# Sparse attention: the ranking of two units interleaved on VectorE, with a ring of eight buffers

### Which function is being tuned?

```python
scores = jnp.einsum('bhqd,bhkd->bhqk', q, k) / np.sqrt(hd).astype(np.float32)
vals, idx = jax.lax.top_k(scores, FACTOR)          # FACTOR = 16, rows of s = 1024
sparse = jnp.zeros_like(flat_scores).at[rows, idx.reshape(-1, FACTOR)].set(vals.reshape(-1, FACTOR)).reshape(scores.shape)
attn = jax.nn.softmax(sparse, axis=-1)
out = jnp.einsum('bhqk,bhkd->bhqd', attn, v)
```

### What does the change do?

The steps of two neighbouring units are interleaved on VectorE. The order in a tick is now: first maximum of unit k, second maximum of k-1, negation and replacement of k, mask of k-1, division. The copy that the replacement writes gets two buffers. For a dense unit the maximum moves to the place of the replacement. The ring grows from 5 to 8 buffers; the exponential, the turning, the outputs, the division and the store are two ticks later than before.

```diff
--- before.py
+++ after.py
@@ -464,7 +464,7 @@
         WIDE = P // GROUP
         SLOTS = 2 * PARTS
         KQ = SLOTS * HD0
-        R, RT = 5, 10
+        R, RT = 8, 10
         Q_PART = (0, 0, 1, 1, 0, 2)
         K_PART = (0, 1, 0, 1, 2, 0)
         q = s.sb("q", [KQ, HEADS0, SEQ], BF16)
@@ -474,7 +474,7 @@
         kc = s.sb("kc", [P, SEQ])
         vc = s.sb("vc", [P, QT, HD1])
         sb = s.sb("sb", [P, R, SEQ])
-        cut = s.sb("cut", [P, SEQ])
+        cut = s.sb("cut", [P, 2, SEQ])
         w = s.sb("w", [P, R, SEQ])
         wT = s.sb("wT", [P, RT, SEQ])
         m8 = s.sb("m8", [P, R, TOPK])
@@ -543,6 +543,9 @@
         def sparse_no(bi, r, k):
             return (bi * ROUNDS + r) * (2 * HEADS0) + k // BLKU * GROUP + k % BLKU
 
+        def order(k):
+            return (k // BLKU * GROUP + k % BLKU) % 2
+
         @b.sync
         def _(e):
             e.wait_ge(pad, 1)
@@ -665,7 +668,7 @@
                         m = e.transpose(pT[:, j, g * P:(g + 1) * P], oT[:, j, g * P:(g + 1) * P], ident[:])
                 m.then_inc(back, 1)
 
-            long_ticks(e, BATCH, ROUNDS, U, [(0, scores), (5, turn), (8, outputs1), (7, outputs0), (9, turn_back)])
+            long_ticks(e, BATCH, ROUNDS, U, [(0, scores), (7, turn), (10, outputs1), (9, outputs0), (11, turn_back)])
 
         @b.scalar
         def _(e):
@@ -724,7 +727,7 @@
                     e.dma_start(scr[f"o{j}"].rearrange("(t p) d -> p t d", p=P)[:, bass.ds(t, 1), :],
                                 o[j][:, u // TU].unsqueeze(1)).then_inc(stored[u // TU], 16)
 
-            long_ticks(e, BATCH, ROUNDS, U, [(0, copy), (4, exp), (5, copy_turned), (8, outputs_out), (12, store)])
+            long_ticks(e, BATCH, ROUNDS, U, [(0, copy), (6, exp), (7, copy_turned), (10, outputs_out), (14, store)])
             for j in range(2):
                 e.wait_ge(stored[j], 32 * (BATCH * ROUNDS + 1))
 
@@ -733,14 +736,13 @@
             e.sem_inc(dmask, R)
             e.sem_inc(o_ok, 2)
 
-            def largest(bi, r, u, phase):
+            def first_eight(bi, r, u, phase):
+                if dense(u):
+                    return
                 n, z = unit(bi, r, u), u % R
                 e.wait_ge(copied, n + 1 + 2)
                 e.sem_inc(passed, 1)
-                if dense(u):
-                    e.reduce_max(m8[:, z, 0:1], sb[:, z, :], AX_X).then_inc(thr_ok, 1)
-                else:
-                    e.max(m8[:, z, 0:8], sb[:, z, :]).then_inc(dve, 1)
+                e.max(m8[:, z, 0:8], sb[:, z, :]).then_inc(dve, 1)
 
             def mask(bi, r, u, phase):
                 n, z = unit(bi, r, u), u % R
@@ -754,18 +756,25 @@
                     e.scalar_tensor_tensor(w[:, z, 0:CUT], sb[:, z, 0:CUT], m8[:, z, TOPK - 1:TOPK],
                                            sb[:, z, 0:CUT], ALU.is_ge, ALU.mult).then_inc(dmask, 1)
 
-            def next_largest(bi, r, u, phase):
+            def without(bi, r, u, phase):
+                n, z = unit(bi, r, u), u % R
+                if dense(u):
+                    e.wait_ge(copied, n + 1 + 2)
+                    e.sem_inc(passed, 1)
+                    e.reduce_max(m8[:, z, 0:1], sb[:, z, :], AX_X).then_inc(thr_ok, 1)
+                    return
+                e.wait_ge(dve, 2 * sparse_no(bi, r, u) + 1)
+                e.sem_inc(passed, 1)
+                e.tensor_scalar(negm[:, z:z + 1], m8[:, z, 0:1], 0.0, -1.0, ALU.max, ALU.mult)
+                e.match_replace(cut[:, order(u), :], m8[:, z, 0:8], sb[:, z, :], NEG).then_inc(dve, 1)
+
+            def threshold(bi, r, u, phase):
                 if dense(u):
                     return
-                n, sn, z = unit(bi, r, u), sparse_no(bi, r, u), u % R
-                e.wait_ge(dve, 2 * sn + 1)
+                z = u % R
+                e.wait_ge(dve, 2 * sparse_no(bi, r, u) + 2)
                 e.sem_inc(passed, 1)
-                e.match_replace(cut[:], m8[:, z, 0:8], sb[:, z, :], NEG).then_inc(dve, 1)
-
-                e.tensor_scalar(negm[:, z:z + 1], m8[:, z, 0:1], 0.0, -1.0, ALU.max, ALU.mult)
-                e.wait_ge(dve, 2 * sn + 2)
-                e.sem_inc(passed, 1)
-                e.max(m8[:, z, 8:16], cut[:]).then_inc(thr_ok, 1)
+                e.max(m8[:, z, 8:16], cut[:, order(u), :]).then_inc(thr_ok, 1)
 
             def divide(bi, r, u, phase):
                 if u % TU != TU - 1:
@@ -788,7 +797,7 @@
                     e.wait_ge(pT_free[j], pT_uses(bi, r, u, phase) + 2)
                 e.sem_inc(o_ok, 1)
 
-            long_ticks(e, BATCH, ROUNDS, U, [(0, largest), (1, mask), (9, divide), (0, next_largest)])
+            long_ticks(e, BATCH, ROUNDS, U, [(0, first_eight), (1, threshold), (0, without), (1, mask), (11, divide)])
 
         @b.gpsimd
         def _(e):
```

### Where does the old version spend its time?

The page is one execution under the profiler, slowest core; times in us unless marked ns, Lnnn a source line. Parts: engine busy times, 40 slices in busy tenths (PEclk is TensorE's granted clock), DMA queues, the critical chain, the costliest instruction groups (busy, mean ns, idle before and its releaser), DMA issues. The chain is left out here.

```text
span 3785.9 us, 79371 instructions
## 1 busy us (share of the span) xinstructions
PE 3084.0 (81%) x22624; PEld 2083.2 (55%) x22625; DVE 2921.8 (77%) x5191; ACT 2400.8 (63%) x4110; POOL 2517.4 (66%) x1422
## 2 busy tenths in 40 slices
PE   8668887887887787778888888777989957699899
PEld 5445554555554455545555555555767734588566
DVE  5489999999999999999999999984643345455444
ACT  3278887888888888888888888873434423122211
POOL 3378988898888988889888888874620056700221
PEclk9878888888888878888888888986999978899999
DMA  6730010420001231000240100104522255522332
GB/s 215 182 68 24 21 37 22 73 59 22 24 22 37 53 63 38 21 25 26 49 75 24 37 22 24 35 7 166 183 90 82 76 197 197 183 67 67 127 118 89
DMA packets 233445, 278.79 MB, mean 74 GB/s; under 512 B 29012, under 2 KB 198740, under 8 KB 232788
## 3 DMA queue, kind: packets, MB, share of 16 engines
q1 hardware_dynamic: 202866, 214.31, 19.7%
q0 software_dynamic: 16384, 48.25, 3.7%
q10 hardware_dynamic: 13794, 11.43, 0.9%
HBM read 136.03 MB, written 137.89 MB: 72 GB/s over the span
## 5 line engine op out<-in xcount | busy, mean ns | idle before, releaser
L808 POOL TENSOR_SCALAR at_w<-at_sb,at_m 128x784 f32<-128x784 f32 x512 | 1148.0, 2242 | 244.8 <-DVE at_m L768 231.0
L622 PE MATMUL at_pT<-ident,at_w 128*128 128x128 f32 x5120 | 843.0, 317 | 324.4 <-ACT at_wT L707 298.0
L622 PEld LDWEIGHTS at_pT<-ident,at_w 128*128 128x128 f32 x5120 | 667.2, 161 | 732.6 <-ACT at_wT L707 528.7
L811 POOL TENSOR_TENSOR at_w<-at_w,at_sb 128x784 f32<-128x784 f32 x512 | 949.7, 1855 | 42.7
L685 ACT ACTIVATE at_sb<-at_pS 128x1024 f32<-128x1024 f32 x640 | 672.0, 1050 | 328.2 <-PE at_pS L610 202.9
L707 ACT ACTIVATE at_wT<-at_pT 128x512 f32<-128x512 f32 x1280 | 706.2, 620 | 3.0 <-PE at_pT L622 2.8
L768 DVE MAX8 at_m<-at_cut 128x8 f32<-128x1024 f32 x512 | 628.8, 1228 | 46.7 <-DVE at_cut L763 3.9
L743 DVE MAX8 at_m<-at_sb 128x8 f32<-128x1024 f32 x512 | 620.4, 1212 | 47.8 <-ACT at_sb L685 30.9
L696 ACT ACTIVATE at_w<-at_w,at_negm 128x1024 f32<-128x1024 f32 x512 | 598.5, 1169 | 58.8 <-POOLq L803 29.0
L763 DVE MATCH_REPLACE8 at_cut<-at_m,at_sb 128x1024 f32<-128x1024 f32 x512 | 618.7, 1208 | 0.5 <-issue 0.5
L612 PE MATMUL at_pS<-at_k,at_q 96*128 96x512 bf16 x1024 | 346.2, 423 | 57.0 <-issue 37.2
(11 more groups left out here) (264 smaller groups left out, 3890.4 us busy)
## 6 DMA issues: line engine op xcount, KB each, us to landing
scr_xs<-at_zero SPq DMA_DIRECT2D x28, 1408.0 KB, 6.1
e_xb<-scr_xs SPq DMA_DIRECT2D x144, 128.0 KB, 2.0
scr_ys<-e_yb SPq DMA_DIRECT2D x144, 128.0 KB, 1.7
at_q<-scr_qP SPq DMA_DIRECT2D x96, 128.0 KB, 4.7
at_k<-scr_kP SPq DMA_DIRECT2D x96, 128.0 KB, 7.0
scr_o<-at_o ACTq DMA_DIRECT2D x64, 128.0 KB, 1.8
rt_o<-scr_o SPq DMA_DIRECT2D x16, 512.0 KB, 4.7
e_raw<-in_e_w POOLq DMA_DIRECT2D x16, 512.0 KB, 5.0
```

The lines of the kernel that those rows point to most:

```text
L622: m = e.transpose(pT[:, j, (c % 4) * P:(c % 4 + 1) * P], w[:, u % R, c * P:(c + 1) * P], ident[:])
L808: e.tensor_scalar(w[:, z, CUT:], sb[:, z, CUT:], m8[:, z, TOPK - 1:TOPK], None, ALU.is_ge).then_inc(pmask, 1)
L811: e.tensor_tensor(w[:, z, CUT:], w[:, z, CUT:], sb[:, z, CUT:], ALU.mult).then_inc(pmask, 1)
```

### What were the times without the change?

| | |
|---|---|
| median of 3 runs | 3786.42 us (3783.51 to 3789.72) |
| the profiled execution | 3787.65 us, span 3785.9 us |
| busy in the span, VectorE (DVE) | 2921.8 us (77%) |
| busy in the span, TensorE (PE) | 3084.0 us (81%) |
| busy in the span, GpSimd (POOL) | 2517.4 us (66%) |
| busy in the span, ScalarE (ACT) | 2400.8 us (63%) |

### What was predicted before the run?

VectorE was taken to bound the attention stage. Saved waits of 77 us, less 19 us at dense units, plus perhaps 10 us from eight buffers, less about 5 us, made 63 us off 3786: 3723 us, between 3695 and 3768.

### Did it help?

New time over old: 1.0091, so slower.

The changed kernel took 3821.49 us, median of 4 runs (3812.72 to 3825.20), against 3786.34 us: a ratio of 1.0091, 95% interval [1.0079, 1.0103]. It is 35 us slower. The profiled execution has a span of 3810.9 us. VectorE's work in the attention stage, from the first maximum to the end of the last division, runs from 178.5 to 2586.1 us (from 179.5 to 2554.5 us before). The stage grew by 33 us, so the loss lies there; the two profiled executions as a whole differ by 25 us.

A forecast was written before the change was run, and what follows sets the result against it.

The forecast's parts named there:

- Its busy time is all work that the change keeps.: VectorE in the attention stage: busy 962.5 of 1000 us, all with operations the change keeps; only their order changes.
- The saved waits: VectorE, before the second maximum: the wait vanishes, the negation costs some 0.08 us; 0.15 us less per unit, 77 us.
- The new wait of the negation behind the first maximum: VectorE, once in each of 128 blocks, at the dense unit: the negation waits an estimated 0.15 us, 19 us.
- GpSimd as the next limit: GpSimd needs 16.4 us per block, VectorE about 17.2: no cut in the steady state, but no catching up after stalls.
- Eight buffers to swallow 10 us of hiccups, 5 us for the drain and the division: Loop's turn: eight buffers save perhaps 10 us; the deeper drain and later division of each tile cost about 5 us.
- the forecast of 63 us: Whole kernel: the sum of the predicted savings and costs, 63 us off 3786.
- The slower side that was named: TensorE and ScalarE wait for the division ending VectorE's tick: 32 tiles at 3 us and more, about 3800 us; slower: 0.07.

### Why was the prediction wrong?

**What decided the time.** The new order moves the last of the four 240-column masks of each block on VectorE, which read two tensors from SBUF, to a moment at which GpSimd multiplies two tensors of its own. This mask then does not end before the multiply has ended: it took 1.083 us instead of 0.46 (0.53 in its old place) in 127 of the 128 blocks, and ended 0.25 to 0.28 us after the multiply each time. The third mask of the block now starts earlier in GpSimd's compare and is held there in part, 0.72 us instead of 0.51. The mean over all masks rose from 485 to 690 ns, 105 us of VectorE, the engine that bounds the stage. In a usual block the masks cost 0.80 us more and the saved waits gave 0.60 us back, and the block went from 17.81 to 18.00 us. Four sets of runs carry this. With only the last mask of each block moved one tick, the time fell from 3821.5 to 3786.3 us, all that was lost. With a replacement that reads one tensor in the mask's place, beside the same multiply (it leaves out the threshold in these columns), that operation took 0.39 us everywhere and the kernel 3756.3 us, 65 us less; the same swap took 18 us off the kernel before. With eight buffers and later lags but the old order, the kernel took 3787.0 us, no change. With the new order but five buffers and the old lags it took 3836.2 us.

The Trainium skill, SBUF — State Buffer, section "Who interferes with whom", says that a VectorE instruction with two SBUF inputs contends with a GpSimd instruction that reads SBUF, while one with at most one such input, outside the two-port modes, does not. By that rule the mask beside the multiply is held and the replacement in its place is not: the traces agree, with 1.083 against 0.392 us. The Trainium skill, on the same page, has the loser blocked for the whole instruction; beside the compare, which also reads SBUF and took 2.24 us, the masks ended 1.16 to 1.19 us after its start when they began in its first 0.7 us, and one that started 1 us into it took 0.46 us. For that part of the rule the measurement decides: the compare holds the mask only in its first 0.9 us or so (1.17 less the 0.26 us that the mask needs once free).

**"Its busy time is all work that the change keeps."** This is the step that failed. The prediction took VectorE's busy time as fixed and put nothing in its sum for a change of it; it measured 105 us more, all in the mask. The operations are the same, but the length of one of them is not a property of the operation alone. A mean length read in the old order could not show it; the timeline of both engines could have raised the question, since in the kernel before the same mask took 0.45, 0.53 and 0.56 us in one block.

**The saved waits: right.** The prediction put the time from the negation to the next operation on VectorE at 0.23 us and what would be left of it at 0.08 us, 77 us in 512 units. From start to next start it went from 0.23 to 0.05 us, 119 to 29 us in total, 90 us saved; the dense unit's own negation, not in the sum, gave 12 us more. The new wait of the negation behind the first maximum, once per block, was estimated at 19 us and measured at 29 us (1.36 instead of 1.14 us from the maximum to the next start, 127 times). With the one-tensor replacement, which takes as long as a mask that is not held, the block came out at 17.04 us where 17.2 was forecast.

**GpSimd as the next limit: right in the steady state.** Its 4.10 us of work per sparse unit, 16.4 us per block, did not bound the block: with the one-tensor replacement it ran at 17.04 us. But this pace decides how GpSimd stands to VectorE. GpSimd starts a unit every 4.15 us within a block and VectorE about every 3.9, so the masks come earlier against the compare with each unit, 0.96, 0.68 and 0.45 us behind its start, and the fourth, which has the dense unit's maximum ahead of it, falls into the multiply.

**Eight buffers to swallow 10 us of hiccups, 5 us for the drain and the division: wrong.** With the old order the eight buffers and later lags swallowed nothing (3787.0 us); with the new order they are worth 15 us, but against stalls that had grown. With the one-tensor replacement in both kernels, the new order has the shorter block by 0.59 us, 76 us in all, and the shorter time by only 12 us: VectorE's idle time ahead of its first maxima rose from 24 to 82 us. At the ten gaps of 3 to 5 us on TensorE at a loop's turn it rose from 19.5 to 41.6 us, and the rest of the rise is short waits that the old order hardly had. That the faster engine has used up its lead over its supply is my reading and not shown. What bounds the refill in detail (the lags, the two score buffers in PSUM, or ScalarE's order of work) was not tried. So even with the held masks out of play the forecast of 63 us would have been five times the 12 us that arrived.

**The slower side that was named**, TensorE and ScalarE waiting for the division at the end of VectorE's tick, 3 us and more in each of 32 tiles, is seen but small. TensorE's matmuls waited 48 us for the division where they had waited 16, about 1 us more per tile, and VectorE lost nothing by it: its next instruction started 0.74 us after a tile's last division, 0.76 us before the change. It was not the cause. That the time came out close to the 3800 us given for this case is chance.

### What carries over to other kernels?

When the order of work on VectorE changes beside a busy GpSimd, lay the timelines of the two over each other and look at what each VectorE operation with two SBUF inputs would meet; its length depends on that. If it meets a two-tensor operation of GpSimd, move it by a tick or let it read one tensor, and look at the timelines again, also behind a stall. A saving on the engine that bounds a pipeline arrives only as far as its supply can follow: before adding up saved waits, see what a gap upstream already costs that engine, and reckon with more: here it went from 2 to 4 us.

### What did the runs show of the hardware that was not expected?

The hold is exact: a two-tensor mask that starts in GpSimd's two-tensor multiply ends 0.25 to 0.28 us after it, whether it was lengthened by 0.4 or by 1.6 us. When the mask started 0.06 or 0.08 us ahead of the multiply, it took its usual 0.46 us and the multiply 2.11 and 2.08 instead of 1.85 us (two cases). GpSimd's compare of one tensor against a column takes longer than the multiply (2.24 against 1.85 us) but holds a two-tensor VectorE instruction only in about its first 0.9 us. And it works the other way too: a compare issued just as a held mask came free took 2.40 instead of 2.24 us, 127 times of 512.
